# Probability scaling with an accumulator output, and the k normalisation and mean square on other engines

## Chip, cores and metric

The kernel runs on one core of a Trainium2 chip. The metric is device time in microseconds (us) of one execution, the median of several runs; lower is better. Engines: TensorE (PE, matmuls and transposes into PSUM), VectorE (DVE), ScalarE (ACT), GpSimd (POOL) and SyncE (SP, which issues the DMAs).

## The reference

Two attention layers, each followed by a feed-forward layer, on x of 2 x 256 x 512 with a context of 2 x 512 x 512. The change lies in the first attention layer, and in one function that the second shares:

```python
var = jnp.mean(xf * xf, axis=-1, keepdims=True)          # _rmsnorm, over the 128 of a head
return (xf * jax.lax.rsqrt(var + EPS)).astype(x.dtype) * w
...
q = _rmsnorm(q, q_norm_w)       # 32 heads of 128
k = _rmsnorm(k, k_norm_w)       # 8 kv heads, each for 4 q heads
scores = jnp.einsum('bhqd,bhkd->bhqk', q, k) * scale + mask
probs = softmax(scores)
out = einsum('bhqk,bhkd->bhqd', probs, v);  x = x + tanh(gate) * (out @ Wo.T)
```

The feed-forward layer behind it multiplies with weights quantised to fp8 and back; the second attention layer has 16 heads of 96 over 768 keys and no norm of q and k.

## The kernel before

Every fp32 matmul is done as three: each operand is kept as a rounded part (hi, written by ScalarE with a copy, L1039, L1071, ...) and a rest (lo, VectorE's subtraction in the helper at L221, GpSimd's at L321 for weights), and `product` (L216 to L218) adds hi*hi, hi*lo and lo*hi.

The first attention layer loops over 8 kv heads. A head has 16 steps, 8 for each of the two sequences; a step is one tile of 128 queries by 512 keys of one q head. I call 8 steps a half head and number them r = 0 to 7. The work is pipelined by program order, the same on every engine; semaphores join them. In step s:

- PE: scores of tile s; transposes of the probabilities of tile s-2 (L703), which wait for the scaling; at r = 2 and 6 the product with v; at r = 5 and 7 an output projection; and one projection for the next half head: q at r = 0 and 1, k and v at r = 3 and 4 ("kv", 0 and 1), transposes of the normalised q at r = 1 and 2 and of k at r = 6 (L772).
- VectorE: row shift of tile s (L1284, a custom reduce with an accumulator); normalisation of q at r = 1 and 2 (L1364) and of k at r = 5 (`normalise_k`, L1370: the tile `kn` in SBUF times a [128,4] factor in SBUF); then `normalise` for tile s-1: reciprocal of the row sum (L1294) and the scaling of the probabilities in place (L1296); then the lo parts, the additions to x (L1322), and the mean square (L1327).
- ScalarE: exponential of tile s with the row sum (L1027); copies out of PSUM; the squares of q and k with an accumulator (L1063); hi parts of the weight pieces of the next head (L315, one each in steps 2 to 11).
- GpSimd: the power -1/2 of the mean square ("root", L345, three per half head: q at r = 0 and 1, k at r = 4); lo parts of the weight pieces (L321); and four of the nine steps of quantising a group of 1024-wide feed-forward weights, one group per half head in the first seven heads: steps 3 and 6 to 8 (L445, L451, L453, L455). The others are VectorE's at r = 0, 1, 3 and 4 (L437 to L449; the last, L449, at r = 4).

The path of a norm is: squares on ScalarE, `mean_square` on VectorE (`sums/128 + eps`, after a wait for ScalarE), root on GpSimd, multiply on VectorE, transposes on PE. SyncE loads a weight piece into one of two slots when GpSimd has made the lo part of the last one in it, and stores a quantised group when its ninth step is done.

`normalise` serves the second attention layer too; there a tile is 128 by 768, and 4 heads have 64 of them.

Of the kernel before, what the change touches and what calls it, by code (L numbers as in the profile page):

```python
# [16 lines left out]
ALU = mybir.AluOpType  # L17
# [47 lines left out]
def build(nc, x_in, ctxT, mask, gates, w0, q_norm, k_norm, ffn_w0, ffn_w1, ffn_b0, ffn_b1,  # L65
          w1_qkv, w1_o, c1T, c2T, w1_w2, out):
    with ExitStack() as ctx:
# [109 lines left out]
        gate, tanh_gate = cols(4), cols(4)  # L177
        norm_w, qk_w = cols(2), cols(1)
        waiter = cols(8)
        k_sum, q_sum = cols(4), cols(4)  # L180
        k_inv, q_inv = cols(4), cols(4)
        k_mean, q_mean = cols(4), cols(4)
        shift, rowsum, rowinv = cols(4), cols(4), cols(4)
        amax, fp8_scale, inv_scale = cols(16), cols(16), cols(16)
        w_scale, w_inv = cols(8), cols(8)
        block_max = cols(BLOCKS := FF // SPARSE)
# [412 lines left out]
        @block.gpsimd  # L599
        def _(pool):  # L600
            pool.memset(ident[:, :], 0.0).then_inc(ident_zero, 1)
            pool.memset(minus_half, -0.5).then_inc(const_ready, 1)
            pool.wait_ge(ident_zero, 1)
            pool.affine_select(out=ident[:, :], in_=ident[:, :], compare_op=ALU.not_equal, fill=1.0, base=0,
                               pattern=[[-1, P]], channel_multiplier=1).then_inc(ident_ready, 1)

            pool.iota(key_int, pattern=[[-1, SPARSE]], base=SPARSE, channel_multiplier=0).then_inc(key_ready, 1)
            pool.memset(ones[:, :], 1.0).then_inc(const_ready, 1)
            pool.wait_ge(const_ready, 2)
            pool.sem_inc(A[0]["raw_done"], RAW_SLOTS)  # L610
            pool.sem_inc(A[1]["raw_done"], RAW_SLOTS)

            def inverse_root(H, what, x):

                n = H * 3 + ROOTS[what, x]
                src, dst = (q_mean, q_inv) if what == "q" else (k_mean, k_inv)
                pool_inv_root(pool, A[0]["meansq"], made(n), A[0]["inv"], src, dst)

            def first_pieces(layer):
                for k in range(FIRST):  # L620
                    piece_lo(pool, layer, k, k)

            def head(layer, i, more):
                for s in range(TILES):
                    if layer == 0:
                        for _, _, what, x, _ in projections(0, i, s, more):
                            if (what, x) in ROOTS:
                                inverse_root(half_of(i, s), what, x)
                    for k in pieces(layer, s, more):
                        piece_lo(pool, layer, k, number(i, k, not more))  # L630
                    if layer == 0 and more:
                        quantise_group(pool, "pool", i, s)


            pool_inv_root(pool, A[0]["var_eps"], 1, A[0]["rstd"], var_eps[:, 0:TT], rstd[:, 0:TT])
            first_pieces(0)
            for what, x in ROOTS:
                inverse_root(0, what, x)
            head(0, 0, True)
            with pool.Fori(1, KVH0 - 1) as i:  # L640
                head(0, i, True)
            head(0, KVH0 - 1, False)


            with pool.Fori(0, TT) as i:
                pool_inv_root(pool, F[0]["var_eps"], made(i), F[0]["rstd"], var_eps[:, 0:1], rstd[:, 0:1])


            for t in range(BATCH):
                pool_inv_root(pool, A[1]["var_eps"], made(t), A[1]["rstd"], var_eps[:, 0:1], rstd[:, 0:1])  # L650
            first_pieces(1)
            for t in range(BATCH, TT):
                pool_inv_root(pool, A[1]["var_eps"], made(t), A[1]["rstd"], var_eps[:, 0:1], rstd[:, 0:1])
            with pool.Fori(0, KVH1 - 1) as i:
                head(1, i, True)
            head(1, KVH1 - 1, False)


            S = F[1]
            pool_inv_root(pool, S["var_eps"], 1, S["rstd"], var_eps[:, 0:1], rstd[:, 0:1])  # L660

            pool.wait_ge(S["w_done"], made(POOL_FROM - 1))
            for g in range(POOL_FROM, GROUPS):
                pool.wait_ge(S["w_hi"], made(g))
# [340 lines left out]
        def _(act):  # L1005
# [46 lines left out]
            def project_hi(layer, n, bank, what, x, b, H):  # L1052
# [2 lines left out]
                act.wait_ge(S["pj_ps"], made(n))  # L1055
                if layer == 0 and what in ("q", "kv"):

                    wait(act, S["meansq"], H * 3 + (x if what == "q" else 2))
                    sums, first = (q_sum, 0) if what == "q" else (k_sum, 2 * x)
                    for r in range(GRP if what == "q" else 2):  # L1060
                        c = r * HD0 if what == "q" else 2 * r * HD0
                        to = (first + r) * HD0
                        last = act.activation(squares[:, to:to + HD0], psum[:, bank, c:c + HD0], ACT.Square,  # L1063
                                              accum_out=sums[:, first + r:first + r + 1])
                    if what == "kv":
                        act.activation(kn[:, 2 * x:2 * x + 2, :], psum[:, bank, :].rearrange("p (t n) -> p t n", t=2)[:, :, 0:HD0],
                                       ACT.Copy)
                        last = act.activation(*projected0(what, x, b, 0, bank), ACT.Copy)
                    last.then_inc(S["pj_act"], 1)
                elif layer == 0:  # L1070
                    act.activation(*projected0(what, x, b, 0, bank), ACT.Copy,  # L1071
                                   scale=qk_w[:, 0:1] if what == "kT" else 1.0).then_inc(S["pj_act"], 1)
                elif what == "vc":

# [163 lines left out]
        def _(dve):  # L1238
# [48 lines left out]
            def normalise(layer, n, s):  # L1287
# [5 lines left out]
                dve.wait_ge(S["exp"], made(n, 2))  # L1293
                dve.reciprocal(rowinv[:, col], rowsum[:, col]).then_inc(S["rowinv"], 1)  # L1294
                dve.wait_ge(S["rowinv"], made(n))
                dve.tensor_scalar(probs[:, s % 2, :], probs[:, s % 2, :], rowinv[:, col], None, ALU.mult)\  # L1296
                   .then_inc(S["probs"], 1)

            def probs_lo(layer, n, s):
                S = A[layer]  # L1300
# [21 lines left out]
                dve.scalar_tensor_tensor(out=x_sb[:, t % TT, :], in0=psum[:, 7 - layer, :], scalar=tanh_gate[:, layer:layer + 1],  # L1322
                                         in1=x_sb[:, t % TT, :], op0=ALU.mult, op1=ALU.add).then_inc(S["x_done"], 1)

            def mean_square(sums, dst):

                dve.tensor_scalar(dst, sums, 1.0 / HD0, EPS, ALU.mult, ALU.add).then_inc(A[0]["meansq"], 1)  # L1327

            def project_lo(layer, n, bank, what, x, b, H):

                S = A[layer]
                dve.wait_ge(S["pj_act"], made(n))
                if what == "vc":
                    dve.tensor_copy(vT[:, SEQ:CTX], psum[0:HD1, bank, SEQ:CTX]).then_inc(S["pj_done"], 1)
                    return
                if layer == 1:
# [4 lines left out]
                    else:  # L1341
                        lo_part(dve, (hi, lo), src).then_inc(S["pj_done"], 1)
                    return
                if what == "q":
                    mean_square(q_sum, q_mean)
                    return
# [6 lines left out]
                if what == "kv" and x == 1:  # L1353
                    mean_square(k_sum, k_mean)

            def normalise_q(H, x, n, bank):

# [3 lines left out]
                if x == 1:  # L1361

                    dve.wait_ge(S["pj_ps"], made(n + 1))
                dve.tensor_tensor(qn.rearrange("p (h n) -> p h n", h=GRP), psum[:, bank, :].rearrange("p (h n) -> p h n", h=GRP),  # L1364
                                  q_inv.unsqueeze(2).broadcast_to([P, GRP, HD0]), ALU.mult).then_inc(S["pj_done"], 1)

            def normalise_k(H):
                S = A[0]
                dve.wait_ge(S["inv"], made(H * 3 + 2))
                dve.tensor_tensor(kn, kn, k_inv.unsqueeze(2).broadcast_to([P, CT, HD0]), ALU.mult).then_inc(S["kn"], 1)  # L1370

            def early(i, s):

# [4 lines left out]
                if r == 2:  # L1378
                    normalise_q(H, 1, n1, bank1)
                    project_lo(0, *qT0, H)  # L1380
                if r == 5:
                    normalise_k(H)

            def attention(layer, i, prev=True, more=True, current=True):
                for s in range(TILES if current else HALF):
# [35 lines left out]
            def attention_layer(layer, heads):  # L1421
                if layer == 0:
                    q0, q1, qT0, qT1, kv0, kv1, kT = all_projections(0)
                    project_lo(0, *q0, 0)
                    normalise_q(0, 0, q0[0], q0[1])
                    project_lo(0, *q1, 0)
# [3 lines left out]
                    normalise_k(0)  # L1430
# [286 lines left out]
```

## Time and profile before

| | |
|---|---|
| Runs | 1335.95, 1338.15, 1341.34 us (median 1338.15) |
| Span of the profiled execution | 1339.4 us |
| PE busy | 1162.4 us, 87% |
| VectorE busy | 891.5 us, 67% |
| ScalarE busy | 567.0 us, 42% |
| GpSimd busy | 362.1 us, 27% |
| First attention layer's loop | about 51 to 645 us |
| Second attention layer's loop | about 850 to 1210 us |

The profile is one execution, so its span is set beside the runs and not taken for them. Busy time is the time in which an engine has an instruction in work, a VectorE or GpSimd instruction that stands for something inside counts as busy. "Idle before" an instruction, with the releaser named, is a wait for a semaphore. The granted clock is a share of TensorE's 2.4 GHz; 0.50 is 1.2 GHz.

### The profile page before, as it was taken

To read this page: it belongs to the slowest core of one execution; us is meant where nothing else is said; L and a number is where in the kernel's file an instruction comes from. 1 tells how busy PE (TensorE), PEld (TensorE's weight loads), DVE (VectorE), ACT (ScalarE), POOL (GpSimd) and SP (SyncE) were. 2 spreads that over 40 slices of the span, in tenths; PEclk is the share of its full clock that TensorE was granted. 3 is DMA by queue.
4 is the path that set the end of the run, shared out by engine and by line. 5 is a ranking of instruction groups with operands and counts; after the bars stand their busy time and mean duration, and the time that the engine had idled before them with its cause. 6 is when DMAs were issued, how large, how long until landed. Compare 5 with 4: busy or idle time off the path is not lost.

```text
span 1339.4 us, 18828 instructions
## 1 busy us (share of the span) xinstructions
PE 1162.4 (87%) x6196; PEld 963.0 (72%) x6196; DVE 891.5 (67%) x1788; ACT 567.0 (42%) x1493; POOL 362.1 (27%) x250
## 2 busy tenths in 40 slices
PE   3778989899898989998778868899999999768998
PEld 2667777787777777786656656778888878556786
DVE  4477777877777778766467783466575666666663
ACT  3354645555454555644232121354454544443100
POOL 3164554726364563611000030011120110003000
PEclk9898989999998989988878988899999999888999
DMA  5021121202021121101131010012010010021000
GB/s 180 1 79 48 50 78 39 70 31 78 31 78 47 47 78 33 53 33 55 49 101 44 0 30 7 10 32 70 24 37 6 23 29 1 22 101 63 1 0 32
DMA packets 27815, 60.08 MB, mean 45 GB/s; under 512 B 3922, under 2 KB 6995, under 8 KB 27764
## 3 DMA queue, kind: packets, MB, share of 16 engines
q1 hardware_dynamic: 27060, 58.88, 13.7%
q8 instruction: 31, 0.51, 0.2%
q10 hardware_dynamic: 704, 0.53, 0.1%
q14 instruction: 20, 0.16, 0.0%
HBM read 51.01 MB, written 8.39 MB: 44 GB/s over the span
## 4 chain that ended last, share of the span: by engine, by line
PE 44%; issue 26%; POOL 15%; DVE 9%; ACT 4%; DMA 1%; POOLq 0%; SPq 0%; ACTq 0%; DVEq 0%
PE psum L216 13%; PE psum L217 12%; PE psum L218 12%; DVE pairs L221 4%; POOL pairs L321 4%; PE psum L703 3%; POOL small L345 3%; POOL plain L451 2%; POOL plain L453 2%; POOL plain L445 2%; ACT pairs L1039 1%; POOL plain L455 1%; POOL pairs L666 1%; PE psum L890 1%; PE psum L844 1%
## 5 line engine op out<-in xcount | busy, mean ns | idle before, releaser
L216 PE MATMUL psum<-pairs 128*128 128x512 f32 (+7 forms) x1584 | 606.1, 383 | 15.6 <-DVE pairs L221 7.1
L217 PE MATMUL psum<-pairs 128*128 128x512 f32 (+7 forms) x1584 | 577.3, 364 | 0.0
L218 PE MATMUL psum<-pairs 128*128 128x512 f32 (+7 forms) x1584 | 576.3, 364 | 0.0
L221 DVE TENSOR_TENSOR pairs<-psum,pairs 128x512 fp32r<-128x512 f32 (+4 forms) x480 | 280.4, 613 | 275.1 <-ACT pairs L1039 191.1
L216 PEld LDWEIGHTS psum<-pairs 128*128 128x128 f32 (+2 forms) x1584 | 303.3, 191 | 69.3 <-issue 14.9
L218 PEld LDWEIGHTS psum<-pairs 128*128 128x128 f32 (+2 forms) x1584 | 301.7, 190 | 49.1
L217 PEld LDWEIGHTS psum<-pairs 128*128 128x128 f32 (+2 forms) x1584 | 304.0, 192 | 39.0
L321 POOL TENSOR_TENSOR pairs<-plain,pairs 128x512 fp32r<-128x512 f32 (+2 forms) x120 | 161.6, 1351 | 427.6 <-ACT pairs L315 427.6
L703 PE MATMUL psum<-ident,plain 128*128 128x128 f32 x896 | 139.8, 285 | 74.2 <-DVE plain L1296 53.7
L345 POOL TENSOR_TENSOR small<-small 128x4 f32<-128x4 f32 (+1 forms) x61 | 61.2, 1004 | 473.6 <-DVE small L1503 252.0
L1027 ACT ACTIVATE plain<-plain,small 128x512 f32<-128x512 f32 x128 | 92.7, 724 | 221.5 <-DVE small L1284 221.5
L703 PEld LDWEIGHTS psum<-ident,plain 128*128 128x128 f32 x896 | 109.0, 145 | 103.5 <-DVE plain L1296 64.0
L1039 ACT ACTIVATE pairs<-psum 128x512 fp32r<-128x512 f32 (+1 forms) x256 | 129.9, 534 | 97.4 <-PE psum L218 92.9
L1296 DVE TENSOR_SCALAR plain<-plain,small 128x512 f32<-128x512 f32 (+1 forms) x192 | 133.1, 693 | 6.8
L1027 ACT ACTIVATE plain<-psum,small 128x768 f32<-128x768 f32 x64 | 57.8, 903 | 101.8 <-DVE small L1277 101.8
L1284 DVE CUSTOM_DVE_ANT_0 plain<-psum,plain 128x512 f32<-128x512 f32 x128 | 87.9, 686 | 1.8 <-issue 1.8
L315 ACT ACTIVATE pairs<-plain 128x512 fp32r<-128x512 f32 (+2 forms) x120 | 72.8, 614 | 16.8 <-DMA plain<-w_qkv 12.9
L1277 DVE TENSOR_REDUCE small<-psum 128x1 f32<-128x768 f32 x64 | 60.6, 947 | 3.9 <-PE psum L218 3.9
L1063 ACT ACTIVATE plain<-psum 128x128 f32<-128x128 f32 x192 | 50.4, 275 | 19.7 <-PE psum L218 19.2
L1322 DVE SCALAR_TENSOR_TENSOR plain<-psum,small,plain 128x512 f32<-128x512 f32 x48 | 35.6, 742 | 10.9 <-PE psum L218 10.9
L890 PE MATMUL psum<-ident,plain 128*128 128x128 f32 x112 | 19.3, 314 | 25.0 <-DVE plain L1485 12.0
L1063 ACT ACTIVATION_READ_ACCUMULATOR plain<-psum 128x1 f32 x192 | 39.6, 206 | 0.0
(101 smaller groups left out, 871.6 us busy)
## 6 DMA issues: line engine op xcount, KB each, us to landing
plain<-w SPq DMA_DIRECT2D x80, 256.0 KB, 2.6
w_scratch<-plain SPq DMA_DIRECT2D x14, 512.0 KB, 2.6
plain<-w_scratch SPq DMA_DIRECT2D x14, 512.0 KB, 3.2
plain<-w_w SPq DMA_DIRECT2D x14, 512.0 KB, 4.2
plain<-w_qkv SPq DMA_DIRECT2D x24, 192.0 KB, 2.3
plain<-ffn_w SPq DMA_DIRECT2D x14, 256.0 KB, 2.8
plain<-w_o SPq DMA_DIRECT2D x16, 192.0 KB, 2.6
plain<-ctxT SPq DMA_DIRECT2D x4, 512.0 KB, 6.5
```

The costliest lines, as they stand in the source:

```text
L216: pe.matmul(o, a[0], b[0], start=first, stop=False)
L217: pe.matmul(o, a[0], b[1], start=False, stop=False)
L218: return pe.matmul(o, a[1], b[0], start=False, stop=last)
L221: return dve.tensor_tensor(pr[1], src, pr[0].bitcast(F32), ALU.subtract)
L321: pool.tensor_tensor(dst[1], (raw, raw1)[layer][0:parts, k % RAW_SLOTS, 0:width], dst[0].bitcast(F32), ALU.subtract).then_inc(A[layer]["ra ...
L345: pool.tensor_tensor(dst, src, minus_half[:, 0:src.shape[1]], ALU.pow).then_inc(done, 1)
L703: last = pe.transpose(psum[:, bank, c * P:c * P + P], probs[:, s % 2, (first + c) * P:(first + c + 1) * P], ident[:, :])
L1027: act.activation(dst[:, s % 2, :], src, ACT.Exp, bias=shift[:, s % 4:s % 4 + 1], scale=scale, accum_out=rowsum[:, s % 4:s % 4 + 1]).then_i ...
L1039: act.activation(pt_p[0][:, first:first + tiles, c:c + P], psum[:, bank, 0:tiles * P].rearrange("p (k n) -> p k n", k=tiles), ACT.Copy)\
L1063: last = act.activation(squares[:, to:to + HD0], psum[:, bank, c:c + HD0], ACT.Square, accum_out=sums[:, first + r:first + r + 1])
L1284: dve.tensor_tensor_reduce(logits[:, s % 2, :], psum[:, s % 2, :], nmask[:, place(s)[2], :], 1.0, BIG, ALU.add, ALU.min, to).then_inc(S["s ...
L1296: dve.tensor_scalar(probs[:, s % 2, :], probs[:, s % 2, :], rowinv[:, col], None, ALU.mult)\
```

## The change

Three edits.

1. `normalise`: the scaling `tensor_scalar` gets a second operation (add) and an accumulator output, the sum of the scaled row, into four unused-before columns `total`. Nothing reads them. This is in both attention layers.
2. `normalise_k` goes from VectorE to GpSimd, right behind the root of k, after a wait for that root to be complete.
3. `mean_square` goes from VectorE to ScalarE, as a copy with scale 1/128 and bias eps, right behind the squares of q0, q1 and the second k, after a wait for ScalarE's own squares. q's sums, means and roots get separate columns for the two tiles, and the waits for the reuse of the columns become looser by one or two roots. VectorE no longer waits for the squares of q (`project_lo` returns at once for q).

```diff
+                if what == "kv":
+                    pool.wait_ge(A[0]["inv"], made(n))
+                    pool.tensor_tensor(kn, kn, k_inv.unsqueeze(2).broadcast_to([P, CT, HD0]), ALU.mult).then_inc(A[0]["kn"], 1)
...
-                    wait(act, S["meansq"], H * 3 + (x if what == "q" else 2))
-                    sums, first = (q_sum, 0) if what == "q" else (k_sum, 2 * x)
+                    root = H * 3 + (x if what == "q" else 2)
+                    wait(act, S["meansq"], root - 2)
+                    sums, first = (q_sum, 4 * x) if what == "q" else (k_sum, 2 * x)
...
                     last.then_inc(S["pj_act"], 1)
+                    if (what, x) in ROOTS:
+
+                        act.wait_ge(S["pj_act"], made(n))
+                        wait(act, S["inv"], root - 2)
+                        sums, means = (q_sum[:, 4 * x:4 * x + 4], q_mean[:, 4 * x:4 * x + 4]) if what == "q" else (k_sum, k_mean)
+                        act.activation(means, sums, ACT.Copy, bias=EPS, scale=1.0 / HD0).then_inc(S["meansq"], 1)
...
-                dve.tensor_scalar(probs[:, s % 2, :], probs[:, s % 2, :], rowinv[:, col], None, ALU.mult)\
-                   .then_inc(S["probs"], 1)
+                dve.tensor_scalar(probs[:, s % 2, :], probs[:, s % 2, :], rowinv[:, col], None, ALU.mult, ALU.add,
+                                  accum_out=total[:, col]).then_inc(S["probs"], 1)
...
-            def mean_square(sums, dst):
-
-                dve.tensor_scalar(dst, sums, 1.0 / HD0, EPS, ALU.mult, ALU.add).then_inc(A[0]["meansq"], 1)
-
             def project_lo(layer, n, bank, what, x, b, H):
 
                 S = A[layer]
+                if layer == 0 and what == "q":
+                    return
                 dve.wait_ge(S["pj_act"], made(n))
...
-            def normalise_k(H):
-                S = A[0]
-                dve.wait_ge(S["inv"], made(H * 3 + 2))
-                dve.tensor_tensor(kn, kn, k_inv.unsqueeze(2).broadcast_to([P, CT, HD0]), ALU.mult).then_inc(S["kn"], 1)
...
-                if r == 5:
-                    normalise_k(H)
```

## Rows read from the trace of the kernel before

**Rows 1.** Busy time by stretch, first attention layer: window, length, busy us (count) per engine, granted clock, DMA.
```profile
51.00:645.00 594.00, 535.89 (x2884) 447.79 (x2884) 440.81 (x1060) 312.26 (x953) 276.87 (x175) 0.95 0.17 53
```

**Rows 2.** Waits, same stretch: who waited for whom, us in total, times, longest.
```profile
PE psum L703 <- DVE plain L1296: 52.0, 19, 4.7
```

**Rows 3.** Timeline of PE: start, us, instruction, [idle before <-releaser].
```profile
78.47 1.11 PE L703 MATMUL psum<-ident,plain 128*128 128x128 f32 x4 [4.71 <-DVE plain L1296]
...
154.73 0.66 PE L703 MATMUL psum<-ident,plain 128*128 128x128 f32 x4 [2.05 <-DVE plain L1296]
192.32 1.11 PE L703 MATMUL psum<-ident,plain 128*128 128x128 f32 x4 [4.19 <-DVE plain L1296]
...
606.38 0.60 PE L703 MATMUL psum<-ident,plain 128*128 128x128 f32 x4
...
617.00 0.66 PE L703 MATMUL psum<-ident,plain 128*128 128x128 f32 x4 [1.08 <-DVE plain L1296]
...
646.23 0.66 PE L703 MATMUL psum<-ident,plain 128*128 128x128 f32 x4 [1.63 <-DVE plain L1296]
```

**Rows 4.** Timeline of all engines around one long wait of PE.
```profile
337.37 0.69 DVE L449 TENSOR_SCALAR plain<-plain 128x1024 f32<-128x1024 f32 x1
337.54 1.38 POOL L345 TENSOR_TENSOR small<-small 128x4 f32<-128x4 f32 x1 [2.47 <-DVE small L1327]
...
338.89 2.36 POOL L451 TENSOR_TENSOR plain<-plain 128x1024 f32<-128x1024 f32 x1
338.95 2.86 DVE L1370 TENSOR_TENSOR plain<-plain,small 128x512 f32<-128x512 f32 x1 [0.28 <-POOL small L345]
...
341.33 2.67 POOL L453 TENSOR_TENSOR plain<-plain 128x1024 f32<-128x1024 f32 x1
...
341.91 2.37 DVE L1296 TENSOR_SCALAR plain<-plain,small 128x512 f32<-128x512 f32 x1
...
344.34 0.90 PE L703 MATMUL psum<-ident,plain 128*128 128x128 f32 x3 [4.19 <-DVE plain L1296]
```

**Rows 5.** Timeline of VectorE at the same step, last head, GpSimd idle.
```profile
604.82 0.69 DVE L1370 TENSOR_TENSOR plain<-plain,small 128x512 f32<-128x512 f32 x1 [0.51 <-POOL small L345]
605.62 0.49 DVE L1296 TENSOR_SCALAR plain<-plain,small 128x512 f32<-128x512 f32 x1
```

**Rows 6.** Busy time by stretch: a half head up to its wait; behind a wait.
```profile
155.00:190.00 35.00, 33.02 (x188) 27.69 (x186) 27.54 (x68) 20.68 (x63) 22.97 (x15) 1.00 0.27 84
...
345.00:346.00 1.00, 1.00 (x5) 0.90 (x4) 1.00 (x3) 0.00 (x0) 1.00 (x1) 0.50 0.00 0
```

**Rows 7.** Durations: L1296 ns min/median/max (51 to 645); groups as busy us, mean ns.
```profile
L1296 DVE TENSOR_SCALAR plain<-plain,small x127: 485/497/2374, 60.0 to 643.0; 128x512 f32<-128x512 f32 x127
...
L1284 DVE CUSTOM_DVE_ANT_0 plain<-psum,plain 128x512 f32<-128x512 f32 x128 | 87.9, 686 | 1.8 <-issue 1.8
...
L1284 DVE DVE_READ_ACCUMULATOR2_ANT small<- 128x1 f32 x128 | 10.6, 83 | 0.0
...
L1013 ACT ACTIVATE small<-small 128x4 f32<-128x4 f32 x1 | 0.2, 207 | 6.0 <-DMA small<-k_norm 6.0
```

**Rows 8.** Groups of GpSimd instructions, first attention layer: busy us, mean ns, idle before.
```profile
L321 POOL TENSOR_TENSOR pairs<-plain,pairs 128x512 fp32r<-128x512 f32 x74 | 99.9, 1350 | 109.1 <-ACT pairs L315 109.1
...
L455 POOL TENSOR_TENSOR plain<-plain,small 128x1024 f32<-128x1024 f32 x14 | 28.3, 2023 | 0.5
```

**Rows 9.** Timeline of all engines, a step without wait, third of a half head.
```profile
327.08 0.49 DVE L1296 TENSOR_SCALAR plain<-plain,small 128x512 f32<-128x512 f32 x1
...
328.09 0.60 PE L703 MATMUL psum<-ident,plain 128*128 128x128 f32 x4
```

**Rows 10.** Second attention layer: L1296's durations; VectorE's timeline in one step.
```profile
L1296 DVE TENSOR_SCALAR plain<-plain,small x64: 619/620/1485, 856.7 to 1198.9; 128x768 f32<-128x768 f32 x64
...
996.64 0.62 DVE L1296 TENSOR_SCALAR plain<-plain,small 128x768 f32<-128x768 f32 x1
...
998.05 1.02 DVE L221 TENSOR_TENSOR pairs<-psum,pairs 128x384 fp32r<-128x384 f32 x2 [0.80 <-ACT pairs L1039]
```

More of the change, by code:

```diff
@@ L179, in build @@
         waiter = cols(8)
[L180 to L183, printed above, removed]
+        k_sum, q_sum = cols(4), cols(8)
+        k_inv, q_inv = cols(4), cols(8)
+        k_mean, q_mean = cols(4), cols(8)
+        shift, rowsum, rowinv, total = cols(4), cols(4), cols(4), cols(4)
         amax, fp8_scale, inv_scale = cols(16), cols(16), cols(16)
@@ L615, in inverse_root @@
                 n = H * 3 + ROOTS[what, x]
-                src, dst = (q_mean, q_inv) if what == "q" else (k_mean, k_inv)
+                c = slice(4 * x, 4 * x + 4)
+                src, dst = (q_mean[:, c], q_inv[:, c]) if what == "q" else (k_mean, k_inv)
                 pool_inv_root(pool, A[0]["meansq"], made(n), A[0]["inv"], src, dst)
+                if what == "kv":
+                    pool.wait_ge(A[0]["inv"], made(n))
+                    pool.tensor_tensor(kn, kn, k_inv.unsqueeze(2).broadcast_to([P, CT, HD0]), ALU.mult).then_inc(A[0]["kn"], 1)
             def first_pieces(layer):
@@ L1056, in project_hi @@
                 if layer == 0 and what in ("q", "kv"):
-                    wait(act, S["meansq"], H * 3 + (x if what == "q" else 2))
-                    sums, first = (q_sum, 0) if what == "q" else (k_sum, 2 * x)
+                    root = H * 3 + (x if what == "q" else 2)
+                    wait(act, S["meansq"], root - 2)
+                    sums, first = (q_sum, 4 * x) if what == "q" else (k_sum, 2 * x)
                     for r in range(GRP if what == "q" else 2):
                         c = r * HD0 if what == "q" else 2 * r * HD0
-                        to = (first + r) * HD0
+                        to = (first + r) % 4 * HD0
                         last = act.activation(squares[:, to:to + HD0], psum[:, bank, c:c + HD0], ACT.Square,
@@ L1343, in project_lo @@
                     return
-                if what == "q":
-                    mean_square(q_sum, q_mean)
-                    return
                 (lo, src), (hi, _) = projected0(what, x, b, 1, bank), projected0(what, x, b, 0, bank)
@@ L1352, in project_lo @@
                 lo_part(dve, (hi, lo), src).then_inc(S["pj_done"], 1)
-                if what == "kv" and x == 1:
-                    mean_square(k_sum, k_mean)
             def normalise_q(H, x, n, bank):
@@ L1364, in normalise_q @@
                 dve.tensor_tensor(qn.rearrange("p (h n) -> p h n", h=GRP), psum[:, bank, :].rearrange("p (h n) -> p h n", h=GRP),
-                                  q_inv.unsqueeze(2).broadcast_to([P, GRP, HD0]), ALU.mult).then_inc(S["pj_done"], 1)
-            def normalise_k(H):
-                S = A[0]
-                dve.wait_ge(S["inv"], made(H * 3 + 2))
-                dve.tensor_tensor(kn, kn, k_inv.unsqueeze(2).broadcast_to([P, CT, HD0]), ALU.mult).then_inc(S["kn"], 1)
+                                  q_inv[:, 4 * x:4 * x + 4].unsqueeze(2).broadcast_to([P, GRP, HD0]), ALU.mult).then_inc(S["pj_done"], 1)
             def early(i, s):
@@ L1423, in attention_layer @@
                     q0, q1, qT0, qT1, kv0, kv1, kT = all_projections(0)
-                    project_lo(0, *q0, 0)
                     normalise_q(0, 0, q0[0], q0[1])
-                    project_lo(0, *q1, 0)
                     normalise_q(0, 1, q1[0], q1[1])
@@ L1429, in attention_layer @@
                         project_lo(0, *pj, 0)
-                    normalise_k(0)
                     project_lo(0, *kT, 0)
```

## The prediction, as put down before the result was known

> **What bounds the kernel now.** I read the stretch of the first attention layer first: TensorE (PE) is busy 535.9 of 594.0 us there, no other engine over 441 [rows 1]. So the question is what fills the 58 us in which PE stands. The view of waits gives nearly all of it to one pair: PE's transposes of the probabilities (L703) wait 52.0 us in 19 waits for the scaling on VectorE (L1296), the longest 4.7 [rows 2]. The reader is to see in PE's own timeline that these waits are not spread over the 128 tiles. One falls in each half head, at its seventh step (r = 6), by turns about 4.2 and 2.05 us [rows 3].
>
> The timeline of all engines around one of them shows the mechanism [rows 4]. At 338.95 VectorE starts normalise_k (L1370), which has two SBUF inputs, 0.06 us after GpSimd started quantisation step L451. It takes 2.86 us, until GpSimd's instruction has ended. Then L1296 starts 0.6 us into GpSimd's L453 and takes 2.37 us, again until just behind its end. PE, ready at 344.34 - 4.19 = 340.15, stands until 344.34. The shorter waits are the first half of a head, where other GpSimd pieces stand in the same place. The same two VectorE instructions with an idle GpSimd take 0.69 and 0.49 us, and PE's transposes at 606.38 then follow without a wait [rows 5]. So this is not VectorE's load, it is two engines excluding each other.
>
> The stall costs more than its length: the granted clock is 0.50 of full (1.2 instead of 2.4 GHz) in the microsecond after PE stood 4.19 us, while it is 1.00 over the whole of 155 to 190 [rows 6].
>
> **What a half head costs without the stall.** From the transposes at 154.73 to those at 192.32, at full clock, there are 37.59 us, of which 4.19 are the wait at its end: 33.40 us of PE work [rows 3, 6]. From the moment PE was ready for the first of these waits (78.47 - 4.71 = 73.76) to the unhindered transposes at 606.38 there are 532.62 us and 14 half heads; at 33.40 they make 467.6. **65.0 us** go if the stall and its slow clock go in each. Waits of 4.2 and 2.05 by turns, 14 of them, make 44 of it, the rest is mostly the slow clock behind them; a check on the size is that the view of waits holds 52.0 in 19 [rows 2], the last five of them in the last head (617.00 to 646.23) [rows 3].
>
> **The change, part by part.**
>
> *normalise_k leaves VectorE.* 15 instructions of 1.8 to 2.9 us in the loop, with the wait for the root before each, leave VectorE's queue [rows 4, 5]. GpSimd gets a 128x512 multiply in place, with a broadcast operand, right behind the root. Its price, not in this trace: from below half of the 1024-wide broadcast multiply, 2.023 / 2 = 1.0 us, from above the plain 128x512 one, 1.35 [rows 8]. I take 1.05, the nearer form, plus 0.1 for its wait on the root. It lies on GpSimd, which is busy 277 of 594 us [rows 1]; k is ready around 338.9 + 1.1 = 340.0 instead of 341.8 and PE's k transpose comes only behind the probabilities' transposes and the product with v, some 3 us after 340.15. Cost 0. Behind it on GpSimd are the quantisation steps and weight pieces, each about 1.1 us later in 33; they gate the weight DMAs of SyncE two steps ahead and the store of a group. Cost 0, and if that cover were gone at most 1.1 x 14 = 15 us.
>
> *Scaling with an accumulator.* Today the tile takes 485 ns at best and 497 in the median, 2374 at worst [rows 7]. The new form's price is not in the trace. From below 485 (nothing lost), nearest is the 128x512 instruction that also gives an accumulator, L1284: 0.686 plus 0.083 for the reading of it, 0.77 in all [rows 7]; from above I set two passes, 1.45. I take 0.77: 0.28 more per tile. What matters is whether it still waits for GpSimd. I take it that it does not, since the long ones disappear also if they merely don't meet L451 and L453, see the rivals.
> The Trainium skill (SBUF — State Buffer, Who interferes with whom) says that tensor_scalar can enter a mode that takes the port pair shared with GpSimd, but not in the form that also writes its accumulator, and that a VectorE instruction with two SBUF inputs contends with GpSimd's reads, the loser standing for the whole instruction. The trace agrees for today's form (2.37 against 0.49) and for L1370 (2.86 against 0.69); no row shows the accumulator form.
> Where do the 0.28 us lie? In the closest steps of a clean stretch L1296 ends 0.52 us before PE's transposes start (327.08 + 0.49 against 328.09) [rows 9]. That leaves 0.24, and the root of the second q may come 0.1 to 0.3 later. I price PE bubbles of 0.15 us per half head: 14 x 0.15 = 2.1 us. At step r = 6 the scaling now starts at about 338.7 and ends by 339.5, 0.6 before PE is ready. In the last half head, five waits are for L1296 itself (the first at 617.00, the last at 646.23 [rows 3]) with no projections to cover it; tiles of 0.49 to 0.69 become 0.77: 0.9 us.
> The same function scales the second layer's 64 tiles of 128x768, 0.62 us now [rows 10]. By L1284 stretched to 768 columns it becomes at most 0.686 x 1.5 + 0.083 = 1.11, so 0.49 longer, 31 us on VectorE. It is covered: L1296 ends at 997.26 and L221 behind it starts only at 998.05, 0.80 idle for ScalarE's copy [rows 10]. 0.5 us.
>
> *Mean square on ScalarE.* VectorE loses 48 small instructions and the waits for ScalarE's squares before them. ScalarE gets 48 of [128,4]; its only row of that size took 0.207 [rows 7], plus a wait for its own squares to end. From above I take 0.4 together. In place of VectorE's instruction and the hop to it, the root starts between 0.2 earlier and 0.2 later. Behind the waiting instruction on ScalarE stand the next weight piece and the next exponential, which waits for VectorE's row shift anyway. 0.3 us in all, with the prologue, where the k multiply is 0.35 dearer on GpSimd than the 0.69 of VectorE [rows 5] and starts earlier.
>
> **Sum.** -65.0, and I keep 1.5 of it back, since head 0's first half head has small waits of other kinds; +2.1 +0.9 +0.5 +0.3. That is -59.7. The profiled execution's span is 1339.4, the three runs' median 1338.15 (1335.95 to 1341.34), which are the same within the runs' spread, so I take it off the median: **1278.5 us**.
>
> **Rivals.**
> *A. The collision moves to L449.* L449 and L447, quantisation steps of the form without accumulator, stay on VectorE. Now L449 starts 0.17 us ahead of the root, which takes 1.38 us [rows 4]. The root will no longer wait for VectorE, and both start at about 337.2. If the root wins, L449 stands for it, about 1 and at most 1.38 us, the row shift and scaling behind it too: L1296 ends near 340.5 against 340.15. 0.3 to 0.6 us in 14 half heads, with at most a little clock: +7, **1286**. For it: the start times are equal within 0.1 us. Against: VectorE's L221 before it may end first. By the skill's rule of the preceding paragraph both are such instructions, so the rule puts this case exactly here.
> *B. The new form excludes GpSimd as the old one did.* Then it depends on where L1296 falls: inside the k multiply it ends at 339.9 and costs nothing; behind the start of L451 it ends near 342.3, a stall of 2.2 with some clock: 14 x 2.5 = 35, **1314**. Against: nothing in the rows; it is the part that they leave open.
> *C. ScalarE becomes late.* Three own waits per half head, 0.4 each, 1.2 us straight onto PE in 15 half heads: 18, **1297**. Against: ScalarE is busy 312 of 594 us [rows 1] and three short waits take 1.2 of 33.
> *D. Slower: the accumulator form itself.* If a tile cost 2.1 us or more, at every tile, five steps in eight would lose 1.61 less some 0.9 of cover, 0.7 each, 80 times: the 60 us are gone, and above this the kernel is slower. At 2.4 us **1362**. For it: no row bounds the form by itself. Against: L1284 reads a tile of this size, reduces it and gives an accumulator in 0.77 [rows 7].
>
> **How the numbers follow.** Forecast 0.68, A 0.14, B 0.07, C 0.07, D 0.04. The range reaches down to 1266 (no bubbles, all waits and clock back, PE's small gaps too) and up over A to C at 1296; B and D are left out, some 0.11, and about as much of the forecast's own spread. A measurement of this kernel can tell about 0.5% (7 us) from no change: faster 0.95, same 0.02, slower 0.03.
>
> **What would show it.** L1296 at 0.69 plus an accumulator row of 0.08 with minimum and maximum together; no row of PE L703 waiting over 1 us for L1296 between 73 and the last head; half heads of 33.4 us; granted clock 1.00 there; first-layer stretch near 535 us; L449 at 0.69 (A would show 1.7). The forecast is wrong if the seventh steps still stall, if another pair takes the place in the waits, or if half heads take over 34.5 us.

## The result

| | before | after |
|---|---|---|
| Median of four runs, beside each other | 1337.05 us (1334.5 to 1341.34) | 1275.34 us (1267.56 to 1275.98) |
| Span of the profiled execution | 1339.4 | 1274.2 |
| Ratio after / before | | 0.9507, 95% interval 0.947 to 0.9544 |

The change makes the kernel 4.9% faster. The forecast was 1278.5 us with a range of 1266 to 1296.

Lines move with the change: PE's transposes of the probabilities are L708 now, the scaling L1308, the row shift L1296, the q normalisation L1369, the k and q transposes L777, the k multiply on GpSimd L622, the mean square on ScalarE L1081.

The kernel after, busy time by stretch, from the middle of the first attention layer's loop and then the second's loop (window, length, busy us and count of PE, weight load, VectorE, ScalarE, GpSimd; granted clock, DMA):

```profile
95.00:550.00 455.00, 454.39 (x2602) 387.85 (x2600) 360.07 (x990) 282.71 (x889) 251.09 (x170) 1.00 0.19 59
...
780.00:1141.00 361.00, 335.38 (x1934) 277.22 (x1933) 248.10 (x476) 169.03 (x370) 38.94 (x35) 0.96 0.11 33
```

PE stands 0.6 us in 455. Before, the same window had this row, with PE busy 416.06 us at a mean granted clock of 0.95:

```profile
95.00:550.00 455.00, 416.06 (x2261) 349.04 (x2261) 345.76 (x819) 242.37 (x747) 230.47 (x145) 0.95 0.18 56
```

The waits of PE in the kernel after, over the whole first layer (51 to 590 us; us in total, times, longest), against 52.0 in 19 of [rows 2]:

```profile
PE psum L708 <- DVE plain L1308: 10.1, 7, 2.0
...
PE psum L216 <- DVE pairs L221: 3.9, 4, 1.4
```

PE's timeline of the kernel after has two of the seven in head 0 and the other five in the last half head, the same five as before (start, us, instruction, idle before); between them, [rows 3]'s long waits have no successor:

```profile
77.32 0.66 PE L708 MATMUL psum<-ident,plain 128*128 128x128 f32 x4 [2.03 <-DVE plain L1308]
...
540.89 0.60 PE L708 MATMUL psum<-ident,plain 128*128 128x128 f32 x4
...
551.73 0.66 PE L708 MATMUL psum<-ident,plain 128*128 128x128 f32 x4 [1.34 <-DVE plain L1308]
...
581.38 0.66 PE L708 MATMUL psum<-ident,plain 128*128 128x128 f32 x4 [1.88 <-DVE plain L1308]
```

The step of [rows 4] in the kernel after, all engines:

```profile
340.06 1.01 POOL L345 TENSOR_TENSOR small<-small 128x4 f32<-128x4 f32 x1 [2.17 <-ACT small L1081]
340.11 0.69 DVE L449 TENSOR_SCALAR plain<-plain 128x1024 f32<-128x1024 f32 x1
...
341.14 1.04 POOL L622 TENSOR_TENSOR plain<-plain,small 128x512 f32<-128x512 f32 x1
...
341.53 0.75 DVE L1308 TENSOR_SCALAR_CACHE_REDUCE plain<-plain,small 128x512 f32<-128x512 f32 x1
...
342.89 0.60 PE L708 MATMUL psum<-ident,plain 128*128 128x128 f32 x4
```

The scaling runs 0.75 us while GpSimd is inside its k multiply, and neither is longer for it. Over all 128 tiles the durations (ns min/median/max) are the plainest view of the new form, to be read against 485/497/2374 of [rows 7]; the accumulator's reading adds a row:

```profile
L1308 DVE TENSOR_SCALAR_CACHE_REDUCE plain<-plain,small x128: 745/746/750, 59.6 to 580.6; 128x512 f32<-128x512 f32 x128
L1308 DVE DVE_READ_ACCUMULATOR plain<-plain,small x128: 81/83/88, 60.2 to 581.2; 128x1 f32 x128
```

**Where the 65.2 us of span went.** From the moment PE was ready for the first of the waits (77.32 - 2.03 = 75.29) to the transposes at 540.89 there are 465.6 us for the 14 half heads, against 532.6: 67.0 us. Up to there the execution after was 1.5 us later than the one before (75.29 against 73.76); in the last half head it loses 0.6 (40.49 from 540.89 to the last wait, against 39.85). That is 64.9 up to the last wait of the layer; all that follows, second layer included, differs by 0.3 in sum. The medians of the runs lie 61.7 us apart; both profiled executions are the slowest of their four.

### The profile page after: what moved, and what is told of

It reads as the page before. It is cut to its first block, busy times and chain, and to the rows that moved or that the text cites. A ratio compares the mean times of both kernels' runs of the same rounds, so it can differ in the third digit from the quotient of the medians.

```text
span 1274.2 us, 19026 instructions
## 1 busy us (share of the span) xinstructions
PE 1141.0 (90%) x6196; PEld 950.7 (75%) x6196; DVE 878.0 (69%) x1916; ACT 576.2 (45%) x1541; POOL 364.2 (29%) x266
## 4 chain that ended last, share of the span: by engine, by line
PE 72%; DVE 9%; issue 8%; ACT 7%; POOL 2%; DMA 2%; ACTq 0%; DVEq 0%; SPq 0%; POOLq 0%
PE psum L216 21%; PE psum L218 20%; PE psum L217 20%; PE psum L708 6%; DVE pairs L221 5%; ACT pairs L1044 2%; PE psum L777 1%; PE psum L895 1%; ACT plain L1032 1%; ACT plain L1069 1%; POOL pairs L671 1%; DMA plain<-w_w 1%; DMA plain<-x_in 1%; PE psum L849 1%; POOL small L345 1%
## 5 line engine op out<-in xcount | busy, mean ns | idle before, releaser
L216 PE MATMUL psum<-pairs 128*128 128x512 f32 (+7 forms) x1584 | 598.6, 378 | 17.0 <-DVE pairs L221 7.6
L217 PE MATMUL psum<-pairs 128*128 128x512 f32 (+7 forms) x1584 | 570.5, 360 | 0.0
L218 PE MATMUL psum<-pairs 128*128 128x512 f32 (+7 forms) x1584 | 570.2, 360 | 0.0
L221 DVE TENSOR_TENSOR pairs<-psum,pairs 128x512 fp32r<-128x512 f32 (+4 forms) x480 | 280.7, 613 | 225.8 <-ACT pairs L1044 140.7
L216 PEld LDWEIGHTS psum<-pairs 128*128 128x128 f32 (+2 forms) x1584 | 299.1, 189 | 71.5 <-issue 14.9
L218 PEld LDWEIGHTS psum<-pairs 128*128 128x128 f32 (+2 forms) x1584 | 297.4, 188 | 47.8 <-issue 0.2
L217 PEld LDWEIGHTS psum<-pairs 128*128 128x128 f32 (+2 forms) x1584 | 299.5, 189 | 37.8
L345 POOL TENSOR_TENSOR small<-small 128x4 f32<-128x4 f32 (+1 forms) x61 | 56.0, 919 | 419.6 <-DVE small L1498 253.0
L1308 DVE TENSOR_SCALAR_CACHE_REDUCE plain<-plain,small 128x512 f32<-128x512 f32 (+1 forms) x192 | 160.4, 835 | 6.8
L708 PE MATMUL psum<-ident,plain 128*128 128x128 f32 x896 | 135.2, 279 | 31.3 <-DVE pairs L221 21.1
L708 PEld LDWEIGHTS psum<-ident,plain 128*128 128x128 f32 x896 | 107.3, 142 | 57.0 <-DVE plain L1308 34.6
L1296 DVE CUSTOM_DVE_ANT_0 plain<-psum,plain 128x512 f32<-128x512 f32 x128 | 87.7, 685 | 5.1 <-issue 5.1
L895 PE MATMUL psum<-ident,plain 128*128 128x128 f32 x112 | 20.6, 333 | 24.1 <-DVE plain L1480 12.0
```

The costliest lines, as they stand in the source:

```text
L216: pe.matmul(o, a[0], b[0], start=first, stop=False)
L217: pe.matmul(o, a[0], b[1], start=False, stop=False)
L218: return pe.matmul(o, a[1], b[0], start=False, stop=last)
L221: return dve.tensor_tensor(pr[1], src, pr[0].bitcast(F32), ALU.subtract)
L708: last = pe.transpose(psum[:, bank, c * P:c * P + P], probs[:, s % 2, (first + c) * P:(first + c + 1) * P], ident[:, :])
L1296: dve.tensor_tensor_reduce(logits[:, s % 2, :], psum[:, s % 2, :], nmask[:, place(s)[2], :], 1.0, BIG, ALU.add, ALU.min, to).then_inc(S["s ...
```

## Experiments

The change has three edits, so there are eight kernels: the two known ones and six with one or two of the edits. Each was compared with the kernel before on its own chip; the ratio is the number to read. "k" is the k normalisation on GpSimd, "acc" the accumulator form, "mean" the mean square on ScalarE. The last stands for all of the third edit, with the separate columns and looser waits that come with it; no run takes it apart.

| edits | ratio | 95% interval | PE's waits for the scaling at r = 6, second and first half head |
|---|---|---|---|
| none | 1 | | 4.19, 2.05 |
| acc | 0.9851 | 0.9819 to 0.9883 | 2.57, 1.50 |
| mean | 0.9801 | 0.9767 to 0.9834 | 3.46, 0.47 |
| acc + mean | 0.9658 | 0.9609 to 0.9707 | 1.84, 0.75 |
| k | 0.9545 | 0.9504 to 0.9586 | none |
| k + acc | 0.9557 | 0.9533 to 0.9582 | none |
| k + mean | 0.9558 | 0.9537 to 0.9578 | none; 1.17 to 1.19 two steps later, in one half head of two |
| all three | 0.9507; again 0.9497 | 0.947 to 0.9544; 0.9473 to 0.9521 | none |

**The accumulator form alone.**

```diff
-  dve.tensor_scalar(probs, probs, rowinv[:, col], None, ALU.mult)
+  dve.tensor_scalar(probs, probs, rowinv[:, col], None, ALU.mult, ALU.add, accum_out=total[:, col])
```

> Kernel before with the accumulator form of the scaling alone (both layers). My theory (the stall is normalise_k standing for GpSimd, then the scaling standing for GpSimd's next step): the second stand goes, the first stays. The scaling then ends 0.75 + 0.08 us after the reciprocal that follows normalise_k, so PE waits about 2.5 us in one half head and 1.4 in the other instead of 4.2 and 2.05: 16 us of waiting less, up to 10 of clock: 1312 to 1321. Rival (it is the scaling's own stand that holds PE, normalise_k is hidden): all of it goes, 1275.

Measured: 1315.88 us. Timeline of all engines at the step:

```profile
327.92 2.37 POOL L451 TENSOR_TENSOR plain<-plain 128x1024 f32<-128x1024 f32 x1
327.98 2.86 DVE L1370 TENSOR_TENSOR plain<-plain,small 128x512 f32<-128x512 f32 x1 [0.28 <-POOL small L345]
330.37 2.70 POOL L453 TENSOR_TENSOR plain<-plain 128x1024 f32<-128x1024 f32 x1
330.95 0.74 DVE L1296 TENSOR_SCALAR_CACHE_REDUCE plain<-plain,small 128x512 f32<-128x512 f32 x1
...
331.76 0.66 PE L703 MATMUL psum<-ident,plain 128*128 128x128 f32 x4 [2.57 <-DVE plain L1296]
```

normalise_k stands for GpSimd as before, 2.86 us; the scaling behind it starts 0.58 us into GpSimd's L453 and takes 0.74, where [rows 4] has 2.37. The first of the two stands alone holds PE 2.57 and 1.50 us, as expected.

**The k normalisation on GpSimd alone.**

```diff
+  pool.wait_ge(A[0]["inv"], made(n))
+  pool.tensor_tensor(kn, kn, k_inv.unsqueeze(2).broadcast_to([P, CT, HD0]), ALU.mult)   # behind the root of k
-  if r == 5:
-      normalise_k(H)                                                                    # on VectorE
```

> Kernel before with the k normalisation on GpSimd alone; scaling in the old form, mean square on VectorE. My theory: without normalise_k the scaling at r = 6 starts near the end of the root or inside the 1.04 us multiply of k, which is short, stands at most 1 us, and PE is not held: 1274 to 1282, no wait of L703 over 1 us outside the last head. Rival (the accumulator form is needed, since the scaling now meets GpSimd's L451 or L321): stands of up to 2.4 us remain, 1300 to 1315.

Measured: 1275.1 us, no wait of PE for the scaling from 95 to 550 us. The intervals of its ratio and of all three overlap (0.9504 to 0.9586, 0.947 to 0.9544). The timeline of all engines shows where the old form of the scaling (L1300 here) falls:

```profile
310.41 1.38 POOL L345 TENSOR_TENSOR small<-small 128x4 f32<-128x4 f32 x1 [2.48 <-DVE small L1331]
...
311.65 0.49 DVE L1300 TENSOR_SCALAR plain<-plain,small 128x512 f32<-128x512 f32 x1
311.87 1.17 POOL L621 TENSOR_TENSOR plain<-plain,small 128x512 f32<-128x512 f32 x1
```

It starts 0.22 us ahead of the k multiply; it is the multiply that then takes 1.17 instead of the 1.04 above. By itself this edit brings about nine tenths of the gain: 4.55% of the 4.93 to 5.03% of all three. What is left over shows in the length of a half head as well, 33.5 us here (the transposes of the probabilities at 312.86 and 346.36) against 33.0 in the kernel after.

**The mean square on ScalarE alone.**

> Kernel before with the mean square on ScalarE alone (and q's separate columns). My theory: VectorE's waits for the squares were covered, and the two stands stay as they are: 1333 to 1340, same waits of 4.2 and 2.05 us. Rival (part of the gain comes from VectorE no longer waiting for ScalarE): over 8 us faster, below 1329.

Measured: 1311.73 us. Both the number and the mechanism expected were wrong: it is about 2% faster. Timeline of all engines (here L1304 is the scaling, L1371 normalise_k, L1292 the row shift):

```profile
323.56 0.21 ACT L1077 ACTIVATE small<-small 128x4 f32<-128x4 f32 x1
...
323.85 1.01 POOL L345 TENSOR_TENSOR small<-small 128x4 f32<-128x4 f32 x1 [2.17 <-ACT small L1077]
323.91 0.69 DVE L449 TENSOR_SCALAR plain<-plain 128x1024 f32<-128x1024 f32 x1
324.52 0.68 DVE L1292 CUSTOM_DVE_ANT_0 plain<-psum,plain 128x512 f32<-128x512 f32 x1
...
324.83 2.38 POOL L451 TENSOR_TENSOR plain<-plain 128x1024 f32<-128x1024 f32 x1
...
325.13 2.62 DVE L1371 TENSOR_TENSOR plain<-plain,small 128x512 f32<-128x512 f32 x1
...
330.29 0.76 PE L704 MATMUL psum<-ident,plain 128*128 128x128 f32 x4 [3.46 <-DVE plain L1304]
```

The two stands are there, 2.62 and then 2.37 us. What has moved is GpSimd: the root starts 0.06 us ahead of L449, not 0.17 behind its start, and takes 1.01 instead of 1.38 us. So L451 starts 0.92 us behind L449's start, in [rows 4] it is 1.52, and what waits for its end comes 0.6 us earlier; PE's wait is 0.73 shorter. In the other half head the gain is larger, 1.58 us of wait: normalise_k is through early enough for the scaling to start 0.37 us ahead of the next weight piece on GpSimd instead of 0.24 behind its start. The kernel before, then this one:

```profile
303.56 1.26 POOL L321 TENSOR_TENSOR pairs<-plain,pairs 128x512 fp32r<-128x512 f32 x1 [0.42 <-ACT pairs L315]
...
303.80 1.31 DVE L1296 TENSOR_SCALAR plain<-plain,small 128x512 f32<-128x512 f32 x1
```

```profile
364.79 0.49 DVE L1304 TENSOR_SCALAR plain<-plain,small 128x512 f32<-128x512 f32 x1
365.16 1.28 POOL L321 TENSOR_TENSOR pairs<-plain,pairs 128x512 fp32r<-128x512 f32 x1 [1.02 <-ACT pairs L315]
...
365.33 0.66 PE L704 MATMUL psum<-ident,plain 128*128 128x128 f32 x4 [0.47 <-DVE plain L1304]
```

The two half heads from the wait at 258.49 to the one at 330.29 take 71.8 us, where the kernel before took 75.2 (192.32 to 267.57). Seven such pairs make 24 of the 26 us. Of the 3.4 us of a pair the shorter waits are 2.3. How the rest divides between less time at the slow clock and a shorter wait of the weight loads for q (below, under "All but the mean square") is not shown.

**All but the accumulator form.**

> Changed kernel with the scaling back in the form without accumulator. My theory: as kpool_only, 1272 to 1280, within 0.4% of the changed kernel: the accumulator form is not what brings the gain once normalise_k is gone. Rival (the scaling then stands for GpSimd behind the k multiply): 1300 or more.

Measured: 1277.97 us, inside the expected range, but 0.5 to 0.6% above the changed kernel and not within 0.4%: the interval of its ratio (0.9537 to 0.9578) overlaps one of the changed kernel's two (0.947 to 0.9544) barely and the other (0.9473 to 0.9521) not at all. And the old form does stand for GpSimd here too, only elsewhere. Timeline of all engines:

```profile
279.93 2.38 POOL L451 TENSOR_TENSOR plain<-plain 128x1024 f32<-128x1024 f32 x1
279.97 2.63 DVE L1308 TENSOR_SCALAR plain<-plain,small 128x512 f32<-128x512 f32 x1
...
285.18 2.68 DVE L1308 TENSOR_SCALAR plain<-plain,small 128x512 f32<-128x512 f32 x1
285.20 2.38 POOL L453 TENSOR_TENSOR plain<-plain 128x1024 f32<-128x1024 f32 x1
287.55 1.46 POOL L321 TENSOR_TENSOR pairs<-plain,pairs 128x512 fp32r<-128x512 f32 x1
...
287.92 0.66 PE L708 MATMUL psum<-ident,plain 128*128 128x128 f32 x4 [1.17 <-DVE plain L1308]
```

The scaling starts 0.04 us behind GpSimd's L451 and takes 2.63, which costs PE's work nothing to speak of; in the next step it takes 2.68, and PE waits 1.17. Over 95 to 550 us the scaling's median is 708 ns and its worst 2703. So the first stand is borne by the pipeline and the second, a step later, costs 1.17, where two in one step, as in [rows 4], cost 4.19. There are six of these waits in that window, 7.1 us in all, about what separates this kernel from the one with all three edits. So the accumulator form is worth something too, once the mean square has moved; on top of "k" alone, which has no such wait, it brings nothing (0.9557 against 0.9545). Nor does the third edit on top of "k" alone (0.9558). The two bring their half per cent only together: the third shortens each half head but lets the old form meet GpSimd's L453, and the accumulator form takes that wait away.

**All but the k normalisation.**

> Changed kernel with the k normalisation back on VectorE at r = 5. By my theory this keeps normalise_k's stand: as acc_only, 1310 to 1321. Rival (with the mean square gone VectorE comes to normalise_k earlier, ahead of GpSimd's step, and the stand goes too): below 1290.

Measured: 1293.88 us, a miss of 16 us under the expected range, and above the rival's 1290. The stand of normalise_k is there (2.62 us), so the rival's "the stand goes" did not happen either; it is the 0.7 us of the mean-square edit again, waits of 1.84 and 0.75 instead of 2.57 and 1.50. Its expectation was put down together with that of "mean" alone, from the same theory, and failed for the same reason.

**All but the mean square.**

> Kernel before with the k normalisation on GpSimd and the accumulator form, mean square left on VectorE (edit 3 undone). My theory: edit 3 brings a gain only while normalise_k is on VectorE, so this is the changed kernel within 0.4%: 1271 to 1280. Rival (edit 3 is worth something in its own right): 1285 or more.

Measured: 1281.05 us, just outside the 1271 to 1280 expected, beside 1272.09 for the changed kernel on the same chip; the intervals of the ratios (0.9533 to 0.9582, 0.9473 to 0.9521) do not meet. So the third edit is worth about 0.6% also on top of the other two, 9 us: less than the rival asked for, more than my theory's nothing. The waits of this kernel and of the changed one on the same chip, 150 to 545 us; first this one:

```profile
PEld psum L776 <- DVE plain L1368: 5.8, 11, 0.5
PEld psum L216 <- DVE pairs L221: 4.8, 11, 0.4
PE psum L216 <- DVE pairs L221: 2.2, 11, 0.2
```

and the changed kernel, run again:

```profile
PEld psum L216 <- DVE pairs L221: 3.2, 11, 0.3
```

PE's weight loads for the first transposes of q (L776) wait 0.5 us per half head for the q normalisation (L1368), and the product with v 0.2; both are gone in the changed kernel. From one such wait to the next are 33.5 us, a half head; in the kernel after a half head is 33.0 (transposes of the probabilities at 314.54 and 347.54), so 14 of them make some 7 us. The wait of the weight loads for the q normalisation is in the kernel before as well, 0.5 us per half head, behind the large ones. Which part of the third edit takes it away, the place of the mean square or the looser waits, is not shown.

**The order on VectorE alone.**

```diff
-  early: if r == 5: normalise_k(H)              # ahead of the scaling
   normalise(layer, n - 1, s - 1)                # the scaling
+  if s % HALF == 5: normalise_k(half_of(i, s))  # behind it
```

> Kernel before with one order changed: at r = 5 VectorE does the scaling first and normalise_k behind it. Nothing moves to another engine, the old form stays, both still exclude GpSimd. My theory (PE is held by the scaling that stands in VectorE's queue behind normalise_k, not by the work as such): the scaling starts about 0.1 us behind the row shift, inside the root's run, and is done before PE comes; normalise_k then stands for L451 up to 2.9 us, PE needs k only 3 us later: 1275 to 1290, no wait of L703 over 1 us in the loop. Rival (the exclusion itself must go): a stand of 2.4 to 2.9 us still reaches PE through the probabilities' rest or the next row shift, 1300 or more.

Measured: 1303.48 us, ratio 0.9718 (0.9692 to 0.9744). My expectation was wrong by its size, the rival's right. Timeline of all engines:

```profile
322.05 0.49 DVE L1296 TENSOR_SCALAR plain<-plain,small 128x512 f32<-128x512 f32 x1
322.16 2.61 POOL L451 TENSOR_TENSOR plain<-plain 128x1024 f32<-128x1024 f32 x1
322.46 2.86 DVE L1370 TENSOR_TENSOR plain<-plain,small 128x512 f32<-128x512 f32 x1
...
325.24 0.68 DVE L221 TENSOR_TENSOR pairs<-psum,pairs 128x512 fp32r<-128x512 f32 x1
...
325.97 0.56 PE L216 MATMUL psum<-pairs 128*128 128x512 f32 x1 [2.12 <-DVE pairs L221]
```

The scaling is early and PE's transposes no longer wait. Behind normalise_k now stands the rest (lo) of the last probabilities, L221, and PE waits for that at the product with v: 2.12 and 1.04 us by turns. I had counted only who needs k, not what else lies behind it in VectorE's queue.

**GpSimd's steps made short.**

```diff
-  last = engine.tensor_tensor(w_a, w_a, w_b, ALU.add)                               # L451; L453 likewise
+  last = engine.tensor_tensor(w_a[:, 0:64], w_a[:, 0:64], w_b[:, 0:64], ALU.add)
```

> Kernel before with GpSimd's quantisation steps L451 and L453 done on 64 of 1024 columns (the quantised weights are left unfinished in the others). VectorE's work is unchanged. My theory (VectorE stands for GpSimd's long instructions): normalise_k and the scaling find GpSimd free or in a shorter piece; the 4.2 us waits of the second half heads go entirely or to under 1.5 us, those of the first (weight pieces of 1.3 us) stay near 2: 1290 to 1310. Rival (VectorE is slow by itself at that step, or by its load): unchanged, 1337.

Measured: 1296.15 us. PE's timeline, one half head of each kind:

```profile
321.54 0.66 PE L703 MATMUL psum<-ident,plain 128*128 128x128 f32 x4 [0.27 <-DVE plain L1296]
357.04 0.66 PE L703 MATMUL psum<-ident,plain 128*128 128x128 f32 x4 [2.06 <-DVE plain L1296]
```

VectorE's own work is untouched, and the 4.19 us waits are 0.27; the 2.05 us ones, where weight pieces stand in the way, have stayed. The partner of the stand is GpSimd's instruction.

**Room on VectorE.**

```diff
+  dve.tensor_reduce(extra[:, col], probs[:, s % 2, :], AX.X, ALU.max)   # first layer, ahead of every scaling
```

> Changed kernel with one more VectorE reduce of 128x512 (result unused) ahead of every scaling of the first layer, about 0.6 us on each of 128 tiles, 78 us of VectorE work. By the margins of the changed kernel (the scaling ends 0.4 to 1.9 us before PE's transposes, 0.4 to 0.8 in six steps of eight) the delay exceeds the margin in a few steps by 0.1 to 0.3: 0.4 us per half head, 6 us, and 4 more in the last head: 1282 to 1292 with PE full outside these. Rival D of the prediction (what the scaling costs more goes onto the path at most steps, 0.7 cover or less): 40 to 80 us, 1315 or more. Rival (VectorE has room throughout): within 2 us of the changed kernel.

Measured: 1280.4 us, ratio 0.9542 (0.9497 to 0.9587), not to be told from the changed kernel by the intervals. Busy time by stretch:

```profile
95.00:550.00 455.00, 454.86 (x2575) 380.83 (x2574) 413.96 (x1089) 281.21 (x883) 251.34 (x170) 1.00 0.19 59
```

VectorE is busy 54 us longer in this window and PE stands 0.14 us in 455. In a close step the accumulator's reading ends 0.05 us before PE starts (VectorE, then PE):

```profile
311.58 0.75 DVE L1310 TENSOR_SCALAR_CACHE_REDUCE plain<-plain,small 128x512 f32<-128x512 f32 x1
312.26 0.08 DVE L1310 DVE_READ_ACCUMULATOR plain<-plain,small 128x1 f32 x1
312.39 0.66 PE L708 MATMUL psum<-ident,plain 128*128 128x128 f32 x4
```

So 0.6 us more per tile is just what the pipeline bears; the 0.28 us of the accumulator form is well inside. I had expected small bubbles in the loop, 1282 to 1292 in all, and there are none. This does not test rival D of the prediction, in which a tile pays only beyond some 0.9 us of cover: 0.28 and 0.6 more are together still inside it. D falls because the new form takes 0.75 us and not the 2.1 it supposed.

**The second layer and the last half head.**

> Changed kernel with the accumulator form in the first attention layer only, the old form in the second. My theory: the second layer's longer scaling (64 tiles, 0.4 us each, 26 us on VectorE) is hidden behind ScalarE's copy, so the time is that of the changed kernel within 3 us. Rival: part of it lies on the path, 5 to 26 us faster than the changed kernel.

Measured: 1270.38 us, ratio 0.9481 (0.9436 to 0.9527), against 0.9507 and 0.9497 for the changed kernel.

> Changed kernel with the accumulator form only where GpSimd is busy: not in the second attention layer and not in the last half head of the first, where five waits of PE are for the scaling itself. By my theory 0.1 to 0.3 us less in each of the five: 1 to 2 us faster than the changed kernel, hard to tell from it. Rival (the second layer's longer scaling costs): 5 us or more faster.

Measured: 1269.77 us, ratio 0.9472 (0.9448 to 0.9496), beside this:

> The changed kernel again, beside the others on one chip: 1268 to 1278.

Measured: 1272.09 us, 0.9497 (0.9473 to 0.9521). The restricted versions come out lower both times, by 0.2 to 0.3%, with intervals that overlap: the second layer's longer scaling costs at most a few us, and whether anything at all is not settled. In the last half head the old form is shorter by itself, but meets GpSimd's weight pieces; the five waits there are 1.35, 1.27, 1.49, 1.44 and 1.63 against 1.35, 1.32, 1.67, 1.32 and 1.89 in the changed kernel run beside it, 0.4 us in sum.

## Why the prediction was right, and where it was not

- *What bounds the kernel.* Right. The stall, its place (r = 6) and its cause stand up to the runs: with the scaling's stand taken away it is shorter, with GpSimd's steps cut short it falls from 4.19 to 0.27 us in the half heads where these steps stand, and where normalise_k leaves VectorE it is gone.
- *65.0 us for 14 half heads.* Measured 67.0. The clean half head is 33.0 us, not 33.40, which goes with the 0.5 us per half head that the weight loads waited for the q normalisation in the kernel before, and which the third edit takes away; against that, head 0 kept a wait of 2.03, which the 67.0 already contain.
- *k multiply on GpSimd, 1.05 us.* Measured 1.044; no cost showed in the loop, as said. (Of the 15 instructions that the prediction puts at 1.8 to 2.9 us the last takes 0.69, with GpSimd idle [rows 5].)
- *Accumulator form, 0.77 us.* The steps are 0.746 plus 0.083, and the next instruction starts 0.08 before the main row's end, so 0.75 from start to read: the size was right. Bubbles of 2.1 us in the loop: this term was mis-sized, it is 0. The last half head was priced 0.9 and lost 0.6.
- *That the new form does not wait for GpSimd.* The rows could not tell this before; 745 to 750 ns over 128 tiles do. The rule that I quoted from the Trainium skill (SBUF — State Buffer, Who interferes with whom) agrees with these rows for the scaling, and rival B falls. For L449 and the root it did not hold: with the root 0.05 us ahead L449 took 0.69 us all the same, so here the measurement decides (more under rival A and at the end). Most of the gain did not need the new form: "k" alone has 0.9545. But the forecast gave it no worth of its own beside the other two edits, and "k + mean" shows that it has about 0.5%.
- *Mean square on ScalarE, +0.3 us with the prologue.* This step failed, in sign. Its price was counted as work and waits; its effect is on timing: on top of the other edits 0.6% (about 9 us), alone about 2%. I had the root starting "between 0.2 earlier and 0.2 later" and gave this no value, and I missed the 0.5 us per half head at the q transposes because it was a wait of PE's weight loads, short and under the large ones.
- *Rival A, L449 behind the root.* The start times were as guessed: root 340.06, L449 340.11. Yet L449 took 0.69 us and the root 1.01; neither stood. So the forecast's case held, by luck in part: the start times were those that A asked for, and the reason given against A ("L221 may end first") was not what decided.
- *Second layer 0.5 us.* The scaling went from 0.62 to 1.013, with the accumulator's reading inside its end, 0.4 more from start to end (0.49 said), and L221's wait for ScalarE behind it shrank by as much: 0.80 [rows 10] to 0.39 in the kernel after:

```profile
903.49 1.01 DVE L1308 TENSOR_SCALAR_CACHE_REDUCE plain<-plain,small 128x768 f32<-128x768 f32 x1
...
904.91 1.02 DVE L221 TENSOR_TENSOR pairs<-psum,pairs 128x384 fp32r<-128x384 f32 x2 [0.39 <-ACT pairs L1044]
```

Set against the profiled spans, the misses of the terms all have one sign: 2.0 us in the half heads, 2.1 in bubbles, 0.3 in the last half head and 1.1 in all behind it make the 5.5 between the 59.7 forecast and the 65.2 measured; the 1.5 held back was used up by the later start. By the medians only 2.0 of it shows, 61.7 instead of 59.7. With the four runs of the kernel before at 1337.05 where the forecast started from 1338.15, that is how 1278.5 came out 3 us above the 1275.34 measured. Luck has a part in it: the edit whose sign was wrong is worth 9 us, three times the miss of the sum, and head 0's wait of 2.03 us and the later start took part of that back.

## What to carry to other kernels

To find two engines that exclude each other, look in the timeline for instructions of one shape whose longest is several times the median, and check that the other engine's instruction ends where they end. One such stand can be covered by the pipeline, as here; what held PE was the second in the same queue. Moving the two-input instruction to the engine that it collided with brought about nine tenths of the gain here; a cheaper reordering brought less than two thirds, since the stand remained in the queue for something else. And an edit that moves an instruction's start by some tenths of a microsecond can be worth more than its own duration, or nothing, depending on what it meets.

## What the runs showed of the hardware that I had not expected

- GpSimd's root on [128,4] and VectorE's L449 on 128x1024 did not hold each other when the root started 0.05 us first (1.01 and 0.69 us, in all 14 places), but the root took 1.38 when L449 had started 0.17 us before it [rows 4]. What decides inside the microsecond, these rows don't tell.
- The scaling with an accumulator has durations within 5 ns of each other over 128 tiles, also while GpSimd works; the plain one had 485 to 2374. GpSimd gains too: its L451 and L453 had means of 2465 and 2626 ns before and 2397 and 2398 after.
- PE at full load over 455 us kept the granted clock at 1.00.
